# Order of the second head's work in an S4D and LoRA kernel: turned columns, low part of B, taps of the second group, and blocks

### Which function is being tuned?

```python
def _get_kernel(log_dt, C, log_A_real, A_imag, length):
    Cc = C[..., 0] + 1j * C[..., 1]
    dt = jnp.exp(log_dt)
    A = -jnp.exp(log_A_real) + 1j * A_imag
    dtA = A * dt[:, None]
    P = dtA[:, :, None] * jnp.arange(length, dtype=jnp.float32)
    Cs = Cc * (jnp.exp(dtA) - 1.0) / A
    return 2.0 * jnp.einsum('hn,hnl->hl', Cs, jnp.exp(P)).real

# cond: x is (128, 64, 1024)
mask = (jnp.arange(Lq) < length[:, None]).astype(u.dtype)
u_m = u * mask[:, None, :]
k_f = jnp.fft.rfft(kernel, n=n); u_f = jnp.fft.rfft(u_m, n=n)
y = jnp.fft.irfft(u_f * k_f, n=n)[..., :Lq]
y = (y + u_m * D[:, None]) * mask[:, None, :]

# ffn: T = 128 * 64 rows of 1024
base = xf @ W_base.T + b_base
logits = xf @ W_router.T
rw, sel = jax.lax.top_k(logits, TOP_K)
rw = jax.nn.softmax(rw, axis=-1)
w = jnp.einsum('tk,tke->te', rw, jax.nn.one_hot(sel, NUM_EXPERTS))
h = jnp.einsum('td,erd->ter', xf, A)
lora = jnp.einsum('ter,te,eor->to', h, w, B) * SCALING
out = x + base + lora
```

### What does the change do?

In the second head (i = 1) ScalarE makes `b2_hi` ahead of the taps' split and copies the turned columns to `hwt_hi` ahead of the two splits of y. VectorE makes `b2_lo` and `hwt_lo` right behind the routing, ahead of the masks; its output sums are spread: segment 2 ahead of `taps_lo`, segments 0 and 1 behind the two state steps, ahead of the turn of the blocks. For the second group (g = 1) `sum_k` moves on TensorE from the second head's low-rank products to the third head, behind its first segment, and `split_k` on VectorE to the third head, behind the state steps of the fourth. SyncE loads the blocks of head j = 1, in every group, as soon as the powers are there, ahead of the wait for the whole table.

```diff
--- before.py
+++ after.py
@@ -390,6 +390,9 @@
 
             def head(i, j, g=None, last=False):
                 if j == 1 and not last:
+
+                    sp.wait_ge(powers_ready, 2 * g + 2)
+                    load_blocks(i + 3, (j + 3) % UNROLL)
                     sp.wait_ge(comb_ready, g + 1)
                 if not last or j + 3 < UNROLL:
                     load_tab((j + 3) % UNROLL)
@@ -398,7 +401,7 @@
                     sp.wait_ge(k_stored, 32 * g + 32)
                 if not last or j + 2 < UNROLL:
                     load_toep(i + 2, (j + 2) % UNROLL)
-                if not last or j + 3 < UNROLL:
+                if j != 1 and (not last or j + 3 < UNROLL):
                     load_blocks(i + 3, (j + 3) % UNROLL)
                 last_head = last and j == UNROLL - 1
                 for s in SEGS:
@@ -687,19 +690,23 @@
                     preload(ACT.Sin)
                     group_sincos(t + 1)
                     preload(ACT.Exp)
+                if isinstance(i, int) and i == 1:
+                    act.wait_ge(b2_in, 16)
+                    act.activation(b2_hi[:], b2_words[:], ACT.Copy, scale=SCALING).then_inc(b2_hi_ready, 1)
                 if j == 1 and t is not None:
                     split_taps(t + 1)
                 act.wait_ge(below_ready, i + 1)
                 act.activation(weight[:], below[:], ACT.Exp).then_inc(weight_ready, 1)
                 if j == 0 and t is not None:
                     group_decay(t + 1)
-                if isinstance(i, int) and i == 1:
-                    act.wait_ge(b2_in, 16)
-                    act.activation(b2_hi[:], b2_words[:], ACT.Copy, scale=SCALING).then_inc(b2_hi_ready, 1)
+                second = isinstance(i, int) and i == 1
+                if second:
+                    split_hw(i)
                 if i_left(i, 1):
                     split_y(i + 1, j + 1, 0, 2 * i + 3)
                     split_y(i + 1, j + 1, 1, 2 * i + 4)
-                split_hw(i)
+                if not second:
+                    split_hw(i)
                 if i_left(i, 2):
                     early_states(i + 2, j + 2)
                 if i_left(i, 3):
@@ -1070,6 +1077,8 @@
                 if i_left(i, 1) and not second:
                     for c in range(3, NV):
                         state_step(i + 1, j + 1, c, g)
+                if isinstance(i, int) and i == 2:
+                    split_k(1)
                 if g is not None:
                     angle_step(g, 8)
                 if i_left(i, 2):
@@ -1080,28 +1089,38 @@
                     dve.wait_ge(s_lo_ready, 5)
                     low_states(dve, 2, 1)
                 route(i)
+                if second:
+
+                    dve.wait_ge(b2_hi_ready, 1)
+                    dve.wait_ge(lora_done, 3)
+                    dve.scalar_tensor_tensor(out=b2_lo[:], in0=b2_words[:], scalar=SCALING, in1=b2_hi[:].bitcast(F32),
+                                             op0=ALU.mult, op1=ALU.subtract).then_inc(b2_lo_ready, 1)
+                    split_hw(i)
                 if i_left(i, 1):
                     mask_y(i + 1, 0)
                     mask_y(i + 1, 1)
                     low_y(dve, i + 1, j + 1, 0, 2 * i + 3)
                 if second:
 
-                    dve.wait_ge(b2_hi_ready, 1)
-                    dve.wait_ge(lora_done, 3)
-                    dve.scalar_tensor_tensor(out=b2_lo[:], in0=b2_words[:], scalar=SCALING, in1=b2_hi[:].bitcast(F32),
-                                             op0=ALU.mult, op1=ALU.subtract).then_inc(b2_lo_ready, 1)
+                    sum_out(i, j, 0)
                 if j == 1 and t is not None:
                     dve.wait_ge(taps_hi_ready, t + 1)
                     dve.tensor_tensor(taps_lo[:], comb[:, 0, :, FCOL:FCOL + P], taps_hi[:].bitcast(F32),
                                       ALU.subtract).then_inc(taps_lo_ready, 1)
-                split_hw(i)
+                if not second:
+                    split_hw(i)
                 if i_left(i, 2):
                     state_step(i + 2, j + 2, 1)
-                    if j == 1 and t is not None:
+                    if j == 1 and t is not None and not second:
                         split_k(t + 1)
                     state_step(i + 2, j + 2, 2)
+                if second:
+                    sum_out(i, j, 1)
+                    sum_out(i, j, 2)
                 if i_left(i, 3):
                     turn_blocks(j + 3, 2 * t + 1 + j // 2 if t is not None else (i + 2) // 2)
+                if second:
+                    return
                 sum_out(i, j, 0)
                 sum_out(i, j, 1)
                 sum_out(i, j, 2)
@@ -1272,6 +1292,9 @@
                     for s in SEGS:
                         pe.wait_ge(out_ready[s], i)
                         linear(j, s, range(HALF))
+                        if isinstance(i, int) and i == 2 and s == SEGS[0]:
+
+                            sum_k(1)
                     pe.wait_ge(y_lo_ready[1], i + 1)
                     linear(j, 2, range(HALF, NC)).then_inc(h_done, 1)
                     next_products()
```

### Where does the old version spend its time?

One profiled execution on the slowest core, in us unless ns is written; L12 is line 12 of the kernel. 1 busy time (PEld: TensorE's weight loads), 2 busy tenths in 40 slices (PEclk: granted clock), 3 DMA queues, 4 the chain that ended last, 5 costly groups with the idle time before them and its releaser, 6 DMA issues.

```text
span 1200.1 us, 23042 instructions
## 1 busy us (share of the span) xinstructions
PE 1182.2 (99%) x6538; PEld 1137.8 (95%) x6538; DVE 849.8 (71%) x2455; ACT 647.4 (54%) x1575; POOL 523.9 (44%) x497
## 2 busy tenths in 40 slices
PE   7989999999999999999999999999999999999998
PEld 6779999999999999999999999999999999999998
DVE  7977767676677767767676676766767777676663
ACT  6745546455465555556455464554556455474450
POOL 1153635435353353544446264264544436354331
PEclk8999999999999999999999999999999999999999
DMA  6623342332332332342332432432433432432410
GB/s 242 200 87 104 94 128 93 99 125 85 107 120 87 110 120 82 115 125 72 121 122 69 127 116 75 127 113 78 126 110 81 126 106 86 126 102 89 127 41 36
DMA packets 96982, 128.87 MB, mean 107 GB/s; under 512 B 45632, under 2 KB 70976, under 8 KB 96960
## 3 DMA queue, kind: packets, MB, share of 16 engines
q1 hardware_dynamic: 96672, 127.56, 34.1%
q0 software_dynamic: 288, 1.05, 0.4%
HBM read 81.46 MB, written 33.69 MB: 96 GB/s over the span
## 4 chain that ended last, share of the span: by engine, by line
PE 93%; DVE 3%; issue 1%; POOL 1%; ACT 1%; SPq 0%; DMA 0%; DVEq 0%; POOLq 0%
PE ps_base L1156 66%; PE ps_base L1179 7%; PE ps_y L1142 7%; PE ps_y L1149 6%; PE ps_u L1132 6%; PE ps_h L1174 1%; DVE w_lo L814 0%; SPq L345 0%; DVE small L745 0%; DVE u_lo L819 0%; DVE small L741 0%; DVE state L844 0%; DVE small L737 0%; POOL comb L274 0%; DMA par<-in_prm_dram 0%
## 5 line engine op out<-in xcount | busy, mean ns | idle before, releaser
L1156 PE MATMUL ps_base<-w_hi,y_hi 128*128 128x384 f32 x1524 | 521.8, 342 | 0.7 <-DVE w_lo L814 0.6
L1156 PE MATMUL ps_base<-w_lo,y_hi 128*128 128x384 f32 x1524 | 516.4, 339 | 0.0
L1156 PE MATMUL ps_base<-w_hi,y_lo 128*128 128x384 f32 x1524 | 515.7, 338 | 0.0
L1156 PEld LDWEIGHTS ps_base<-w_hi,y_hi 128*128 128x128 f32 x1524 | 286.5, 188 | 4.7 <-DVE w_lo L814 0.9
L307 POOL TENSOR_TENSOR s_lo<-state,s_hi 128x512 fp32r<-128x512 f32 (+1 forms) x123 | 158.7, 1290 | 296.1 <-ACT s_hi L561 293.6
L1156 PEld LDWEIGHTS ps_base<-w_lo,y_hi 128*128 128x128 f32 x1524 | 286.5, 188 | 0.3
L1156 PEld LDWEIGHTS ps_base<-w_hi,y_lo 128*128 128x128 f32 x1524 | 286.7, 188 | 0.0
L313 POOL TENSOR_TENSOR y_lo<-ym,y_hi 128x512 fp32r<-128x512 f32 x63 | 85.6, 1359 | 320.5 <-ACT y_hi L577 320.5
L555 ACT ACTIVATE ps_y<-state,tab 64x128 f32<-64x128 f32 x384 | 139.7, 364 | 116.9 <-DVE state L844 112.9
L844 DVE TENSOR_TENSOR state<-state,ps_y 128x128 f32<-128x128 f32 x384 | 110.0, 287 | 126.1 <-ACT ps_y L556 120.7
L577 ACT ACTIVATE y_hi<-ym 128x512 fp32r<-128x512 f32 x127 | 78.1, 633 | 139.7 <-DVE ym L861 139.7
(11 more groups left out here) (152 smaller groups left out, 1583.9 us busy)
## 6 DMA issues: line engine op xcount, KB each, us to landing
xt_slot<-in_xt_dram SPq DMA_DIRECT2D x64, 512.0 KB, 3.9
slots<-in_x_dram SPq DMA_DIRECT2D x64, 512.0 KB, 3.5
out_dram<-slots SPq DMA_DIRECT2D x63, 512.0 KB, 2.9
toep<-k_dram SPq DMA_DIRECT2D x64, 128.0 KB, 3.1
tab<-comb SPq DMA_DIRECT2D x126, 64.8 KB, 3.0
blocks<-comb SPq DMA_DIRECT2D x488, 8.0 KB, 1.8
w_words<-in_w_all_dram SPq DMA_DIRECT2D x8, 580.0 KB, 9.1
slots<-bias_rows POOLq DMA_DIRECT2D x2, 512.0 KB, 8.3
```

What stands on the lines that cost most here:

```text
L1156: mm = pe.matmul(ps_base[s][:, 0:SEG[s + 1] - SEG[s]], y[:, j % 2, c, :], w[:, c, SEG[s]:SEG[s + 1]], start=(c == begin and n == 0), stop= ...
```

### What were the times without the change?

| | |
|---|---|
| measured time, median of 3 | 1201.76 us (1201.7 to 1202.16) |
| profiled execution, own time | 1201.83 us |
| its span | 1200.1 us |
| TensorE matmul busy | 1182.2 us (99%) |
| VectorE busy | 849.8 us (71%) |
| ScalarE busy | 647.4 us (54%) |
| GpSimd busy | 523.9 us (44%) |

### Did it help?

The kernel needs nearly the same time, 0.29% less.

The changed kernel takes 1198.82 us (1198.39 to 1199.0, 10 runs) against 1202.03 us for the kernel before, measured beside it (1201.66 to 1203.1, 10 runs): 3.21 us less, ratio 0.9971 with a 95% interval of 0.9963 to 0.998. The profiled execution took 1198.51 us; its span is 1196.8 us against 1200.1.

What follows compares the result with a forecast made beforehand. TensorE, busy 99% of the span, sets the time, so only the start can gain: 5.2 us at the second head's end, less 2.0 in the third head and 1.1 before the fourth, is 2.1 us; 1199.7 us, range 1198.2 to 1201.3.

Steps and rivals of the forecast that it cites:

- The step on VectorE's order: Second head: with only `b2_lo` left between `hw` and `hwt_lo`, TensorE resumes 3.3 us sooner and waits under 1 us.
- The step on the clock: Behind TensorE's second-head stop: clock 0.61 of full, nine or ten slow matmuls cost about 1.6 us; TensorE should keep its clock.
- The step on what the third head gives back: Third head: taps 0.3 us, a sum's wait 0.9, convolution's wait for states 0.6, small waits 0.2 are lost again.
- the last wait, sized 1.1 us: Fourth head's start: TensorE, there at 94.0, waits for the turn of the blocks near 94.4 and starts at 95.1.
- a gain within 0.2%: Whole kernel: the changed time lies within 0.2% of the kernel before, chance 0.57, against 0.40 for faster by more.

### Why the prediction held, and which of its terms did not

**The cause of the gain.** The kernel became 3.2 us faster (1202.03 to 1198.82 us) because the third head starts at 73.77 us instead of 79.10, of which 3.24 us are left at the fourth head's start and at the end. The start had been held twice at nearly the same time. First, TensorE stood for 4.1 us for the low part of the turned columns and then ran half as fast; the last slow product was issued at 78.42 us, and by the 0.32 us between them TensorE was free near 78.75. Second, the blocks landed behind the whole table, and VectorE turned them ahead of the output sums that the third head waits for; the turn at 78.34 us, the sum from 78.57 to 78.96, the head at 79.10. The change shortened the first, and took the second away twice over: the first output sum now stands ahead of the turn, and the blocks come early. With the blocks loaded early, and nothing else changed, the kernel took 1201.67 us against 1202.32, no gain that can be told from none. Keeping TensorE at work in the stop, so that the clock stays up, made the kernel before slower (1203.76 against 1201.88 us), and with the early blocks 2.3 us faster (1200.01 against 1202.32).

The early blocks are needed for a second reason. With the blocks loaded late again, and all else changed, the kernel took 1202.01 us, no gain at all, though the third head started at 73.80 us, as early as in the changed kernel. There the turn came at 79.74 us instead of 77.19, and the state steps stand behind it on VectorE: the third head's convolution waited 2.68 us for the states, the clock fell to 0.62 behind that wait, and the fourth head started at 97.13 us instead of 94.00.

**The step on VectorE's order was right.** I said that with only B's low part left ahead of the low part of the columns, TensorE would resume 3.3 us sooner, near 71.3 us, after a stop of under 1 us. It resumed at 71.22 us instead of 74.59, 3.37 us sooner, after 0.79 us. With the columns put back behind the masks it resumed at 73.28 us and the kernel took 1200.42 us, 1.6 us more.

**The step on the clock was right in kind, and its size was too large.** I said that the slow matmuls behind the stop cost 1.6 us and would run at full speed. The granted clock behind the stop is 1.00 in the changed kernel. The nine products from 75.84 us on took 2.91 us before, until TensorE was free near 78.75; with the stop filled and the blocks early the same nine took 1.59 us. So the clock's price is 1.3 us. The 0.35 us from there to the third head at 79.10 were the wait for the turn and the sum, which my sum doesn't have. It counted 5.2 us from the old start to the new one (5.33 us measured) because the one term was too large by about what the other lacked, and because the change took that wait away too; this is luck.

**What I left out is the price of late blocks.** I spoke of the blocks only to say that moving them brings nothing in later groups, and gave them no price in the first. Loaded late, they cost the whole gain, as told above.

**The step on what the third head gives back was right in its total.** I reckoned 2.0 us: 0.3 for the taps, 0.9 for a sum, 0.6 for states, 0.2 for small waits. The third head took 20.23 us from start to start against 18.14 before, 2.09 us more. Around the taps and the sum 1.08 us were lost instead of 1.2, as the wait for the sum was 0.56 us and not 0.9. Around the waits of 0.27 and 0.33 us for the states 0.50 and 0.59 us were lost instead of 0.8, as the first matmul behind a wait is slower: the next one starts 0.31 to 0.34 us behind it instead of 0.24.

**The step that failed is the last wait, sized 1.1 us, that measured nothing.** I said that the store of k would go out near 84.1 us, the turn of the next blocks follow near 94.4, and TensorE, there at 94.0, wait until 95.1. The store went out at 83.70 us, but the turn came at 92.88, and TensorE started the fourth head at 94.00 without a wait. I had carried over the 3.09 us from the store's issue to the next transfer's. That time depended on what was ahead of it: before, the 512 KB load of x was issued at 83.58 us and the table's transfers at 83.95, and the store followed at once, at 85.14. In the changed kernel the load had gone out at 80.25 us and the table's by 81.7, so that the store stood alone and took 1.50 us. With the load held back until just ahead of the store, it took 2.61 us, the turn came at 95.45, TensorE waited 1.80 us and the kernel took 1200.88 us: the wait that I had feared is real, and so is the reason that it didn't come. Without it my sum is 5.2 - 2.0 = 3.2 us, the measured gain. The range (1198.2 to 1201.3 us) held the time; the middle, 1199.7, was 0.9 us too high by this term. By this term too I held a gain within 0.2% the likelier (0.57 to 0.40); the measured one is nearly 0.3%.

**What stays open.** With the taps put back in the second head the kernel's runs lay between 1198.93 and 1202.07 us; in the slowest, the traced one, the clock fell to 0.50 behind a stop of 3.2 us. Whether it stayed up in the shortest ones wasn't traced. No run undid the place of the output sums alone, so their share isn't measured; that they free the third head's start from the blocks is read from the kernel with late blocks, where it starts at 73.80 us.

### What carries over to other kernels?

When an engine's longest wait is to be shortened, look for the next thing that would hold the same start: here it was the turn of the landed blocks, at 78.3 us against the old start at 79.1, and the profile's list of TensorE's waits didn't show it. When it is moved out of the way of one start, look at what stands behind it in the engine's order: with late blocks it no longer held the third head's start, but it held the states of its convolution, and took the whole gain. A transfer's time is read together with what was issued just ahead of it; if the change parts the two, the old time doesn't carry over. A slow clock behind a stop is worth its slow matmuls only where nothing else holds the work behind them.

### What did the runs show of the hardware?

The clock did not fall behind every long stop of TensorE. It stayed at 1.00 behind a stop of 2.78 us (with the turned columns put back behind the masks) and was 0.62 over the 4 us behind one of 2.68 us (with the blocks put back behind the table). It was 0.50 behind one of 3.23 us (with the taps put back in the second head) and one of 4.14 us (the kernel before with early blocks). With transposes in the stop of the kernel before, two waits of 0.97 and 1.92 us were left, which ended 4.9 us apart, and it was 0.75 over the 3 us behind the second. So the length of the last stop alone doesn't tell it. Matmuls of 384 to 388 columns start 0.32 us apart at the lower level and 0.18 at the upper, which are the levels of 1.2 and 2.4 GHz. The Trainium skill, "TensorE: Matmul & The Clock Gate", part 1, "What's actually happening", says that the clock is either at half or at full rate, and that the same kernel can run another number of matmuls at half rate from run to run. The intervals agree with the first. On the second, two traces with the same wait for the turned columns differ: behind the 4.11 us of the kernel before the clock was 1.00 for 1 us and 0.53 in the 3.5 us after, behind the 4.14 us with early blocks it was 0.50 from the start. The runs between 1198.93 and 1202.07 us of one kernel would go with it too, which no trace here shows.

The same subtraction `taps_lo` of 128x256 took 0.42 us when it started just ahead of GpSimd's `y_lo` (with the taps put back), 1.27 us when it started 0.29 us behind it (the changed kernel), and 2.40 us when it started 0.28 us behind GpSimd's addition of the bias (with the columns put back). The two later ones end near the end of the GpSimd instruction (74.57 against 74.29 us, 76.71 against 76.43), so they waited it out. The Trainium skill, "SBUF — State Buffer", section "SBUF: two separate sides", says that a VectorE instruction with two SBUF inputs and a GpSimd instruction that reads SBUF exclude each other, and that whichever starts first keeps the other out until it ends; these three cases agree.
